# GpSimd makes the low half of a split weight in two instructions of 256 columns

### What is the reference?

```python
ln_out = layernorm(hidden_states, ln1_s, ln1_b)
qkv = ln_out @ w_qkv + b_qkv
q, k, v = jnp.split(qkv, 3, axis=-1)
ctx = merge_heads(attention(split_heads(q), split_heads(k), split_heads(v), ltor_mask))
x = hidden_states + ctx @ w_ao + b_ao
ln_out = layernorm(x, ln2_s, ln2_b)
q = ln_out @ w_q + b_q
kv = encoder_states @ w_kv + b_kv
...
x = x + ctx @ w_co + b_co
ln_out = layernorm(x, ln3_s, ln3_b)
x = x + gelu(ln_out @ w1 + b1) @ w2 + b2
# last attention, one head of 512 features, over the encoder states
return x + alpha * (softmax(x @ w_q.T @ (enc @ w_k.T).T / sqrt(512)) @ (enc @ w_v.T) @ w_o.T)
```

### Which lines change?

In GpSimd's program the subtraction that makes the low half of a chunk is issued as two instructions, one for columns 0 to 255 and one for columns 256 to 511. The semaphore counts once for a chunk as before, on the second.

```diff
+PIECE = H // 2
...
             def rest_of_block(n):
                 for c in range(C - VECTOR_CHUNKS.get(BLOCKS[n], 0)):
                     pool.wait_ge(w_hi[n], c + 1)
-                    pool.tensor_tensor(block_part(n, LO)[:, c], staged[:, n % STAGES, c],
-                                       block_part(n, HI)[:, c].bitcast(F32), ALU.subtract).then_inc(w_lo[n], 1)
+                    for first in range(0, H, PIECE):
+                        last = pool.tensor_tensor(block_part(n, LO)[:, c, first:first + PIECE],
+                                                  staged[:, n % STAGES, c, first:first + PIECE],
+                                                  block_part(n, HI)[:, c, first:first + PIECE].bitcast(F32),
+                                                  ALU.subtract)
+                    last.then_inc(w_lo[n], 1)
```

### What does the profiler show before the change?

How to read it: one execution, slowest core, us unless ns; L and a number is a source line. 1 busy time by engine, 2 the same in 40 slices (tenths; PEclk the granted TensorE clock), 3 DMA queues, 4 the chain that set the end, 5 groups by cost and what they waited for, 6 DMA issues and landing times.

```text
span 291.2 us, 4344 instructions; the slowest of 8 cores (281.9 to 291.2 us)
## 1 busy us (share of the span) xinstructions
PE 248.9 (85%) x1528; PEld 195.4 (67%) x1528; DVE 199.5 (68%) x401; ACT 159.4 (55%) x349; POOL 108.3 (37%) x98
## 2 busy tenths in 40 slices
PE   0298997597999879989569998979996999999996
PEld 0276985464667536876357765647895999879795
DVE  1789547599799822876957999853889577644232
ACT  2381730886789853443647987674753446563320
POOL 0178391895112092083910294064026304060000
PEclk9999999797999959999969999999999999999999
DMA  6957699999680006909995754003008445200002
GB/s 77 367 172 252 180 157 207 268 293 211 120 121 0 1 3 196 160 24 210 144 172 161 101 64 146 0 2 117 28 2 269 163 163 176 99 0 0 2 0 72
DMA packets 12117, 35.69 MB, mean 123 GB/s; under 512 B 1472, under 2 KB 4800, under 8 KB 9408
## 3 DMA queue, kind: packets, MB, share of 16 engines
q1 hardware_dynamic: 12096, 35.42, 50.5%
HBM read 25.46 MB, written 0.52 MB: 89 GB/s over the span
## 4 chain that ended last, share of the span: by engine, by line
PE 51%; DVE 18%; ACT 12%; DMA 11%; issue 4%; SPq 3%; DVEq 0%; ACTq 0%
PE ps L860 10%; PE ps L1025 7%; PE ps L1036 6%; PE ps L908 6%; PE ps L846 5%; PE ps L935 5%; DMA packed_q<-queries 4%; DMA staged<-in_weights 4%; ACT pT L477 4%; ACT tile L464 4%; DVE w L716 3%; DVE tile L663 3%; DVE tile L655 3%; PE ps L898 3%; DMA xr<-in_x 2%
## 5 line engine op out<-in xcount | busy, mean ns | idle before, releaser
L284 POOL TENSOR_TENSOR w<-staged,w 128x512 fp32r<-128x512 f32 x50 | 70.8, 1445 | 80.3 <-ACT w L417 68.7
L464 ACT ACTIVATE tile<-tile,least 128x512 f32<-128x512 f32 x64 | 46.9, 733 | 12.9 <-DVE least L663 12.9
L663 DVE CUSTOM_DVE_ANT_0 tile<-tile,away 128x512 f32<-128x512 f32 x64 | 53.4, 837 | 0.0
L655 DVE SCALAR_TENSOR_TENSOR tile<-ps,mask 128x512 f32<-128x512 f32 x64 | 43.6, 683 | 14.1 <-PE ps L898 14.1
L908 PE MATMUL ps<-ident,tile 128*128 128x128 f32 x256 | 43.5, 296 | 8.9 <-ACT tile L464 8.2
L477 ACT ACTIVATE pT<-ps 128x512 f32<-128x512 f32 x64 | 38.5, 602 | 16.1 <-PE ps L908 16.0
L908 PEld LDWEIGHTS ps<-ident,tile 128*128 128x128 f32 x256 | 32.1, 150 | 21.8 <-ACT tile L464 17.3
L417 ACT ACTIVATE w<-staged 128x512 fp32r<-128x512 f32 x52 | 28.5, 620 | 16.5 <-DMA staged<-in_weights 12.7
L898 PE MATMUL ps<-packed_k,packed_q 96*128 96x512 f32 x64 | 29.1, 460 | 9.6 <-DMA packed_q<-queries 5.5
L846 PE MATMUL ps<-enc,w 128*128 128x512 f32 x96 | 36.4, 462 | 0.0
L716 DVE TENSOR_TENSOR w<-staged,w 128x512 fp32r<-128x512 f32 x30 | 27.0, 944 | 4.2 <-ACT w L417 4.1
(11 more groups left out here) (84 smaller groups left out, 344.2 us busy)
## 6 DMA issues: line engine op xcount, KB each, us to landing
staged<-in_weights SPq DMA_DIRECT2D x20, 1024.0 KB, 9.2
packed_k<-keys SPq DMA_DIRECT2D x24, 256.0 KB, 8.5
packed_q<-queries SPq DMA_DIRECT2D x24, 128.0 KB, 7.9
staged<-in_enc SPq DMA_DIRECT2D x1, 1024.0 KB, 7.2
bias_out<-in_rows SPq DMA_DIRECT2D x3, 256.0 KB, 8.3
xr<-in_x SPq DMA_DIRECT2D x2, 256.0 KB, 5.0
xh<-in_x SPq DMA_DIRECT2D x2, 256.0 KB, 7.0
bias_v<-in_rows SPq DMA_DIRECT2D x2, 256.0 KB, 10.3
```

The source lines that it names most:

```text
L284: pool.tensor_tensor(block_part(n, LO)[:, c], staged[:, n % STAGES, c], block_part(n, HI)[:, c].bitcast(F32), ALU.subtract).then_inc(w_lo[ ...
L464: act.activation(tile[:, u % TILES], tile[:, u % TILES], ACT.Exp, scale=-1.0, bias=least[:, u % TILES:u % TILES + 1], accum_out=rowsum[:, ...
L655: dve.scalar_tensor_tensor(tile[:, u % TILES], score_bank(u), -float(HD) ** -0.5, mask[:, t], ALU.mult, ALU.mult).then_inc(masked, 1)
L663: dve.tensor_tensor_reduce(out=tile[:, u % TILES], in0=tile[:, u % TILES], in1=away[:, t], scale=1.0, scalar=3.0e38, op0=ALU.add, op1=ALU.min,
```

### How fast was the old version?

| | |
|---|---|
| time, median of 3 runs (lowest to highest) | 292.25 us (291.95 to 293.29) |
| the profiled execution: its time, its span on the slowest core | 293.0 us, 291.2 us |
| PE busy | 248.9 us (85%) |
| DVE busy | 199.5 us (68%) |
| ACT busy | 159.4 us (55%) |
| POOL busy | 108.3 us (37%), of it 70.8 us in the 50 low halves of weights |
| chain that ended last | PE 51%, DVE 18%, ACT 12%, DMA 11% |
| DVE L663 (adds the mask's offset) | 64 of 837 ns |
| DVE L716 (low half of a weight) | 30 of 944 ns |

### What was predicted before the run?

The prediction took TensorE to bound most of the span, with VectorE, slowed by GpSimd, in a few stretches. Gains of 1.2 (head), 1.1 (MLP) and 0.8 us (attentions) made 3.1: 292.25 to 289.2 us, range 286.3 to 292.4.

### What happened to the run time?

The edit saved 1.5% of the run time.

The kernel after takes 288.03 us, the median of 4 runs (287.66 to 293.0), against 292.1 us of 4 runs before (291.9 to 293.29). The two medians differ by 4.1 us. The ratio of the mean times is 0.985, with a 95% interval of 0.982 to 0.988, about 4.4 us less.

A forecast was written before the change was run, and what follows sets the result against it.

The forecast's parts named there:

- Turns of about 0.5 us instead of 1.0: Where VectorE and GpSimd both work within SBUF, each turn of GpSimd was to cost VectorE 0.5 us, not about 1.0.
- 1.2 us at the head: At the head VectorE was to meet more but shorter turns, 7 of 1.0 us becoming about 12 of 0.5: 1.2 us gained.
- 1.1 us at the start of the MLP: Three subtractions lose 0.5 instead of 1.0 us each; unsplit bias additions behind them take some back: 1.1 us gained.
- 0.8 us in the attentions: Two short instructions fit into one turn, so some eight operations on the chain gain about 0.1 us each: 0.8 us.
- GpSimd's extra time stays off the path: Up to 0.2 us more a chunk, up to 11 us over 54, off the path: GpSimd works 37%, TensorE never waits.
- the sum of 3.1 us: Whole kernel: the gains at the head, the MLP's start and in the attentions together, 292.25 to 289.2 us.
- The strongest way to the other side: Halves collide twice, GpSimd's blocks take half again as long, 20 more operations lose 0.2 us each: about 295 us; slower 0.09.

### Why was the prediction right in its direction and short in its size?

The main cause of the measured gain of 1.5% (a ratio of 0.985; medians 292.1 and 288.03 us) is that VectorE's operations which read SBUF twice, or copy or scale within it, wait for the one instruction that GpSimd has under way, and that this instruction is now half as long. At the head such a subtraction took 1.65 us beside whole chunks, 1.11 beside halves and 0.83 beside quarters, and 0.69 with GpSimd idle: a wait of 0.96, 0.42 and 0.14 us, each time 0.3 us less than the instruction of GpSimd takes. With the halves at the head alone the kernel had a ratio of 0.994 to before, with them everywhere else 0.992, and the product of 0.986 is the change's 0.985.

- **Turns of about 0.5 us instead of 1.0.** Right: the wait fell from 0.96 to 0.42 us.
- **1.2 us at the head, from 7 turns of 1.0 us becoming 12 of 0.5.** The cause was right and the size too small: the stretch fell from 15.84 to 13.62 us with only these two blocks halved, 2.2 us. The mis-sized term is the 12 turns. On the way to the end of the first product stand ten operations of VectorE within SBUF, four low halves of x and three each of casts and subtractions of a weight. Seven of them waited before, 7.1 us in all; all ten waited after, 4.8 us in all. (The forecast's own numbers, 7 times 1.0 less 12 times 0.5, give 1.0 and not 1.2 us.)
- **1.1 us at the start of the MLP, with some taken back by the bias additions.** Right. The three subtractions took 3.44 us instead of 5.11, 1.7 us less, and the two operations behind them, beside the bias additions, took 2.2 us instead of 1.8. The MLP went from 41.10 us to 39.86 on every core with these halves that kept its clock. On the cores where the clock fell behind the longer wait it was 42.6 us before (the last section).
- **0.8 us in the attentions, because two short instructions fit into one turn, as the casts do.** Wrong in its mechanism. The operation that adds the offset took 0.68 us beside halves, its time alone, not the 1.06 that was forecast. A half fits in while VectorE reads PSUM, and then it is GpSimd that waits: 2.03 us for a chunk instead of 1.59. What was gained came from VectorE being less late: in the last group of the cross attention TensorE waited 0.87 us for VectorE before and not after, and the group took 30.9 to 31.1 us instead of 32.06 in every kernel with halves or quarters in the blocks made meanwhile.
- **Nothing forecast between the second norm and the cross attention.** Missed. The two operations, from SBUF to SBUF, that turn the cross attention's mask into its offset took 1.32 us instead of 2.99 beside the halves of one block, and with that block halved alone the stretch was 12.36 us instead of 13.75. They are too small a group to stand on the page.
- **GpSimd's extra time stays off the path.** Wrong. GpSimd's later low half held back a load in the queue until it went out directly ahead of the last packed keys and queries of the self attention, and TensorE waited for those: 14.5 us for the group of heads instead of 12.3. With the packed tiles issued ahead of the load it took 12.4 us on the median core, and still 14.4 on two of eight. GpSimd had no part of the chain that ended last before, and 9% of it after. "TensorE never waits for it" holds for direct waits, but the loads that GpSimd's semaphores release are waited for.

That the sum of 3.1 us came near the 4.4 us measured is in part luck: a term too small by 1.0 us (the head) and one that was missing (1.4 us, the mask's offset) stand against a loss that was missing (2.3 us in the self attention), and the profiled execution lost another 1.4 us ahead of the first score, most of it to a lower clock that no run ties to the change or clears of it.

The strongest way to the other side was that the halves collide twice, so that GpSimd's blocks take half again as long and VectorE loses time at 20 more operations. The first half of it came in part: at the head GpSimd took 2.0 us a chunk with halves and 2.3 with quarters, where it took 1.6 before. The second didn't: VectorE's waits fell. The step to quarters ended on that side, 1.0% slower than whole chunks, and its largest loss stood behind a late GpSimd: the load behind GpSimd at the head came 4.6 us later, so that the stretch to the first score took 17.6 us instead of 13.8.

### What carries over to other kernels?

- Where GpSimd and VectorE both work within SBUF, VectorE's wait goes with the length of GpSimd's instruction (here 0.3 us less than it). A length to try is what VectorE spends on an operation that needn't wait: here 256 columns (0.7 us) beside an operation of 0.68 us on PSUM took the wait away in full. Shorter isn't better without end: 128 columns cut the wait again and made the kernel 1.0% slower than whole chunks.
- The engine that yields gets later. Look at what its semaphores release, a load above all, and at what stands behind that load in the same queue.
- A group that is small on the page can be on the chain. List what else runs while the changed instruction runs, on the chain and off it.

### What did the runs show of the hardware that was not expected?

A wait of TensorE that is a little shorter may keep its clock. At the start of the MLP TensorE waited 2.55 us for VectorE before, on every core, and 1.32 us after. Core 0, busy time and granted clock (the number ahead of the last two), before and then after:

```profile
212.00:216.00 4.00, 1.74 (x9) 1.14 (x8) 3.97 (x4) 2.55 (x5) 3.62 (x3) 1.00 0.78 279
216.00:220.00 4.00, 3.71 (x17) 3.27 (x18) 3.90 (x9) 0.47 (x1) 0.00 (x0) 0.71 0.60 246
220.00:224.00 4.00, 4.00 (x24) 3.60 (x23) 0.72 (x2) 0.70 (x2) 0.00 (x0) 0.86 0.84 240
```

```profile
212.00:216.00 4.00, 2.68 (x18) 2.30 (x18) 3.93 (x6) 1.95 (x4) 2.61 (x2) 1.00 0.97 385
216.00:220.00 4.00, 4.00 (x28) 3.66 (x27) 2.98 (x7) 1.01 (x2) 0.00 (x0) 1.00 0.13 16
```

Before, the clock fell behind the wait, to 0.71 and 0.86 on the mean of two stretches of 4 us, which is part of the time at the lower level of 1.2 GHz; after, it stayed at 2.4 GHz. In the records such a drop at the start of the MLP stands on 12 of 24 cores in the three profiled executions with whole chunks there, and on none of 40 in the five with halves or quarters. With whole chunks, cores with the drop took 42.6 us for the MLP, cores without it 41.1. The drop goes with the longer wait, but half of the cores with that wait kept their clock, and no run changed the wait alone.

The stretch of low clock from 31 us on, on all eight cores of the profiled execution after, is another kind: TensorE was busy, and neither of its two levels was granted. Core 3 after, a part of it:

```profile
34.00:40.00 6.00, 6.00 (x32) 5.37 (x32) 3.54 (x7) 1.64 (x4) 4.26 (x6) 0.81 1.06 135
```

The Trainium skill, page "TensorE: Matmul & The Clock Gate", section "Seeing it yourself", tells of a current limit that takes a whole die to 13/16 of its clock, which is 0.81. The trace agrees in the size, and here all cores of both dies have it, for 15 us on cores 0 to 3 and 8 to 9 us on cores 4 to 7. The first execution of the kernel with the packed tiles ahead of the load differs: there the 0.81 stands on two cores of a die alone, from 21 to 182 us, and its other two cores kept the upper level in that time but for drops to the lower one. Why it came in these two of eight profiled executions, no run here shows.
